# A four-layer fused kernel: the inputs of its state-space scan are computed in another order and form

### What does this kernel compute?

```python
# B=4, S=256, D=256 tokens x; ctx (4,256,128)
x = x + ssm(ctx, z=layernorm(x))           # state-space scan, 256 channels, 16 states
x = x + transformer_block(layernorm(x))    # attention, 16 heads, and 8 experts, top 2
x = x + einsum('bln,bmn->blm', layernorm(x), softmax(energy(ctx)))
x = x + bit_linear_ffn(layernorm(x))

# ssm, the part that matters here
u = silu(conv1d(in_proj @ ctx) + conv_b)
dt_lo, Bm, Cm = split(x_proj @ u)          # 8, 16 and 16 rows
delta = softplus(dt_w @ dt_lo + dt_b)
for each token: state = state * exp(delta * A) + (delta * u) * Bm;  y = sum(state * Cm)
y = (y + D * u) * silu(z)

# softmax(energy(ctx)) of the third line: query and key are projections of ctx
energy = query @ key.T;  attention = softmax(energy)
```

### What was edited?

One projection makes B and C (twice, on rows 0 to 63) and dt (rows 64 to 71) in two banks, half by half as u comes; one copy brings all of it to SBUF. The row of B is made from two fp32r pieces (high and low) instead of three bf16 pieces; its weights are picked by constant index, so TensorE's loop over the states is unrolled. Softplus comes ahead of four of the eight exponentials of the later softmax; the other four follow the first decays. That softmax is kept in x_hat, normalised on GpSimd behind the scan's first product, and transposed after the scan. The correction of softplus moves from GpSimd to VectorE. z is normalised inside eight silu instructions. The blank rows of x_rows are written behind C's rows 4 to 11.

```diff
@@ sync
-            sp.wait_ge(pool_m, POOL_M[("blank",)])
-            for e in range(E):
-                sp.dma_start(x_rows[e * CAP:e * CAP + P, :], blank[:, e % 3, :]).then_inc(ld_rows, 16)
-                sp.dma_start(x_rows[e * CAP + P:e * CAP + CAP, :].rearrange("(a p) d -> p a d", p=P),
-                             blank[:, 0:1, :].to_broadcast([P, NT - 1, DX])).then_inc(ld_rows, 16)
             sp.wait_ge(act_m, ACT_M[("bc",)])
             sp.dma_start(bc_all, bc_s).then_inc(bc_out, 16)
...
                 sp.dma_start(c_row[:, n % 2, :], bc_all[NS + n].partition_broadcast(P)).then_inc(c_in[n % 2], 16)
+                if 4 <= n < 4 + E:
+                    e = n - 4
+                    sp.wait_ge(pool_m, POOL_M[("blank",)])
+                    sp.dma_start(x_rows[e * CAP:e * CAP + P, :], blank[:, e % 3, :]).then_inc(ld_rows, 16)
+                    sp.dma_start(x_rows[e * CAP + P:e * CAP + CAP, :].rearrange("(a p) d -> p a d", p=P),
+                                 blank[:, 0:1, :].to_broadcast([P, NT - 1, DX])).then_inc(ld_rows, 16)
@@ gpsimd
-            p1 = du[:].rearrange("p a (t n) -> p (a t) n", n=S)
-            pool.wait_ge(dve_m, DVE_M[("inv1",)])
-            pool.tensor_tensor(p1, p1, inv1[:].unsqueeze(2).to_broadcast([P, NT, S]), ALU.mult).then_inc(pool_m, 1)
-
-            for h in range(EH):
-                pool.wait_ge(act_m, ACT_M[("relu", h)])
-                pool.wait_ge(dve_m, DVE_M[("err_t", h)])
-                pool.tensor_tensor(weighed[:, h, :], weighed[:, h, :], drive[:, h, :], ALU.subtract).then_inc(pool_m, 1)
+            pool.wait_ge(ld_small, 7 * 16)
+            pool.tensor_copy(rows_f[:], rows_s[0:64, :]).then_inc(pool_m, 1)
...
             weigh(0, 0, 0, True)
+            pool.wait_ge(dve_m, DVE_M[("inv1",)])
+            pool.tensor_tensor(x_hat[:], x_hat[:], inv1[:].unsqueeze(2).to_broadcast([P, NT, S]), ALU.mult).then_inc(pool_m, 1)
             weigh(1, 1, 0, False)
@@ scalar
-            for c in range(2):
-                act.wait_ge(pe_m, PE_M[("dt", c)])
-                act.activation(dt_lo[:, 512 * c:512 * c + 512], ps[0:DR, 2 + c, :], ACT.Copy).then_inc(act_m, 1)
+            act.wait_ge(pe_m, PE_M[("bc", 1)])
+            act.activation(bc_f, ps[0:64 + DR, 0:2, :].rearrange("p c t -> p (c t)"), ACT.Copy).then_inc(act_m, 1)
...
-            act.wait_ge(dve_m, DVE_M[("neg1",)])
-            for t in range(NT):
-                if t == NT // 2:
-                    act.wait_ge(dve_m, DVE_M[("rest1",)])
-                    act.activation(bc_s, ps[0:2 * NS, 0:2, :].rearrange("p c t -> p (c t)"), ACT.Copy).then_inc(act_m, 1)
-                act.activation(du[:].rearrange("p a t -> p (a t)")[:, t * S:(t + 1) * S], bank(4 + t // 2, t % 2 * S, t % 2 * S + S),
-                               ACT.Exp, bias=neg1[:, t:t + 1], accum_out=sum1[:, t:t + 1]).then_inc(act_m, 1)
+            def raised(tiles):
+                for t in tiles:
+                    act.activation(x_hat[:, t, :], bank(4 + t // 2, t % 2 * S, t % 2 * S + S), ACT.Exp, bias=neg1[:, t:t + 1],
+                                   accum_out=sum1[:, t:t + 1]).then_inc(act_m, 1)
...
+            act.wait_ge(dve_m, DVE_M[("neg1",)])
+            raised(range(NT // 2, NT))
...
-            for b in range(B):
-                act.wait_ge(pe_m, PE_M[("p1T", b)])
-                act.activation(att1[:, :, b, :], bank(4 + b).rearrange("p (h m) -> p h m", h=2), ACT.Copy).then_inc(act_m, 1)
...
             act.activation(duT, ps[:, 6:8, :].rearrange("p c t -> p (c t)"), ACT.Copy).then_inc(act_m, 1)
+            raised(range(NT // 2))
...
-            act.wait_ge(dve_m, DVE_M[("ln_z",)])
-            act.activation(z[:], z[:], ACT.Silu).then_inc(act_m, 1)
+            act.wait_ge(dve_m, DVE_M[("shift",)])
+            for t in range(NT):
+                last = act.activation(z[:, t // 2, t % 2, :], x_tok[:, t, :], ACT.Silu, scale=rstd[:, t:t + 1], bias=shift1[:, t:t + 1])
+            last.then_inc(act_m, 1)
...
+            for b in range(B):
+                act.wait_ge(pe_m, PE_M[("p1T", b)])
+                act.activation(att1[:, :, b, :], bank(4 + b).rearrange("p (h m) -> p h m", h=2), ACT.Copy).then_inc(act_m, 1)
@@ tensor
-            pe.wait_ge(act_m, ACT_M[("u", 1)])
-            for first, (lo, hi) in ((2, (96, 96 + DR)), (0, (0, 96))):
+            for h in range(EH):
+                pe.wait_ge(act_m, ACT_M[("u", h)])
                 for c in range(2):
-                    for h in range(EH):
-                        last = mm(ps[0:hi - lo, first + c, :], xproj_s[:, h, lo:hi], u[:, h, c * 512:c * 512 + 512], h == 0, h == 1)
-                    last.then_inc(pe_m, 1)
+                    last = mm(ps[0:64 + DR, c, :], xproj_s[:, h, 32:96 + DR], u[:, h, c * 512:c * 512 + 512], h == 0, h == 1)
...
-                    last = mm(bank(2 + c), rows_s[:, bass.ds(n, 1)].to_broadcast([96, P]), bc_parts[:, c * 512:c * 512 + 512])
+                    last = mm(bank(2 + c), rows_f[:, n:n + 1].to_broadcast([64, P]), bc_parts[:, c * 512:c * 512 + 512])
...
-            with pe.Fori(1, NS // 2) as j:
+            for j in range(1, NS // 2):
...
+            pe.wait_ge(pool_m, POOL_M[("norm1",)])
+            for b in range(B):
+                for t in range(2):
+                    for nh in range(2):
+                        last = pe.transpose(bank(4 + b, nh * S + t * P, nh * S + t * P + P), x_hat[:, 2 * b + t, nh * P:nh * P + P],
+                                            ident_s[:])
+                last.then_inc(pe_m, 1)
@@ vector: six passes that split B and C into three bf16 pieces, and eight that normalise z, become
+            dve.wait_ge(act_m, ACT_M[("bc",)])
+            dve.tensor_copy(bc_parts[:], bc_f[0:64]).then_inc(dve_m, 1)
+            dve.wait_ge(dve_m, DVE_M[("high",)])
+            dve.tensor_tensor(bc_parts[32:64, :], bc_f[32:64], bc_parts[32:64, :].bitcast(F32), ALU.subtract).then_inc(dve_m, 1)
...
+            dve.scalar_tensor_tensor(out=shift1[:], in0=mv[:, :, 0], scalar=-1.0, in1=rstd[:], op0=ALU.mult, op1=ALU.mult).then_inc(dve_m, 1)
...
+                dve.tensor_tensor(weighed[:, h, :], weighed[:, h, :], drive[:, h, :], ALU.subtract).then_inc(dve_m, 1)
...
+            dve.wait_ge(act_m, ACT_M[("p1", NT // 2 - 1)])
+            dve.reciprocal(inv1[:], sum1[:]).then_inc(dve_m, 1)
```

### What did one profiled run look like?

One profiled execution on the slowest core, in us unless ns is written; L12 is line 12 of the kernel. 1 busy time (PEld: TensorE's weight loads), 2 busy tenths in 40 slices (PEclk: granted clock), 3 DMA queues, 4 the chain that ended last, 5 costly groups with the idle time before them and its releaser, 6 DMA issues.

```text
span 704.8 us, 9008 instructions
## 1 busy us (share of the span) xinstructions
PE 589.1 (84%) x2873; PEld 408.1 (58%) x2877; DVE 433.0 (61%) x818; ACT 323.1 (46%) x725; POOL 278.6 (40%) x254
## 2 busy tenths in 40 slices
PE   6868999982889999999999997209999999817875
PEld 3234555532767888788788876204666666515343
DVE  4898999978656756865694632401454222267894
ACT  4686888873256125514532554003333333202785
POOL 2045888863354434434533540380244333201120
PEclk9857999995899999999999999558999999958897
DMA  8992222243000010001000069231111111030000
GB/s 308 319 292 100 89 89 89 89 149 139 40 2 1 1 60 0 0 0 60 0 0 0 1 242 419 93 105 30 31 46 48 47 45 47 27 126 0 1 31 30
DMA packets 20460, 56.33 MB, mean 80 GB/s; under 512 B 2792, under 2 KB 12912, under 8 KB 18256
## 3 DMA queue, kind: packets, MB, share of 16 engines
q1 hardware_dynamic: 17840, 48.87, 20.1%
q0 software_dynamic: 2592, 7.11, 3.2%
HBM read 41.21 MB, written 14.76 MB: 79 GB/s over the span
## 4 chain that ended last, share of the span: by engine, by line
PE 50%; issue 14%; DVE 12%; POOL 12%; ACT 6%; DMA 4%; POOLq 0%; SPq 0%; DVEq 0%; ACTq 0%
PE ps L823 46%; POOL probs L481 5%; POOL qT L474 4%; POOL x_rows L510 2%; DMA bc_all<-b_row 2%; PE ps L1145 1%; DVE drive L1263 1%; DVE stats L1238 1%; DVE g_h L1727 1%; DVE hid_f L1754 1%; POOL kT L474 1%; PE ps L1106 1%; DVE var L1245 1%; DMA w_all<-y_rows 1%; ACT hid_r L795 0%
## 5 line engine op out<-in xcount | busy, mean ns | idle before, releaser
L823 PE MATMUL ps<-w_all,x_blk 128*128 (+1 forms) x184 | 85.6, 609 | 0.7 <-ACT x_blk L754 0.7
L481 POOL TENSOR_TENSOR probs<-probs,row_inv 128x256 f32<-128x256 f32 x64 | 52.6, 843 | 76.5 <-DVE row_inv L1426 76.5
L455 POOL TENSOR_TENSOR weighed<-state,c_row 128x1024 f32<-128x1024 f32 x30 | 70.3, 2364 | 27.0 <-PE ps L823 14.7
L1327 DVE TENSOR_TENSOR_SCAN state<-decay,ps 128x1024 f32<-128x1024 f32 x32 | 71.5, 2274 | 6.2 <-PE ps L823 3.2
L523 POOL DMA_INDIRECT y_rows<-y_blk,goal x23 | 28.3, 1230 | 93.9 <-DVE y_blk L1678 50.5
L686 ACT ACTIVATE probs<-ps,neg_max 128x256 f32<-128x256 f32 (+1 forms) x128 | 52.0, 423 | 27.6 <-DVE neg_max L1421 27.5
L823 PE MATMUL ps<-weighed,ident_s 128*128 128x512 f32 x128 | 62.0, 608 | 2.5 <-DVE weighed L1355 2.2
L474 POOL TENSOR_TENSOR qT<-rope_a,rope_b 128x512 f32<-128x512 f32 x32 | 40.8, 1276 | 49.1 <-DVE rope_b L1412 49.1
L823 PE MATMUL ps<-kT,qT 128*128 128x128 f32 (+1 forms) x256 | 57.9, 350 | 2.2 <-POOL qT L474 2.2
L823 PE MATMUL ps<-wo_s,oT 128*128 128x256 f32 x256 | 57.7, 380 | 0.8 <-ACT oT L713 0.8
L1686 DVE TENSOR_TENSOR hid_m<-gate_a,ps 128x512 f32<-128x512 f32 x23 | 15.8, 687 | 63.7 <-PE ps L823 63.7
(11 more groups left out here) (295 smaller groups left out, 1341.5 us busy)
## 6 DMA issues: line engine op xcount, KB each, us to landing
w_all<-in_experts SPq DMA_DIRECT2D x8, 1536.0 KB, 11.9
c_row<-bc_all SPq DMA_DIRECT2D x16, 512.0 KB, 3.6
x_rows<-blank SPq DMA_DIRECT2D x8, 903.0 KB, 10.8
wq_s<-in_wq SPq DMA_DIRECT2D x1, 2048.0 KB, 10.7
l_raw<-in_gate1T SPq DMA_DIRECT2D x2, 1024.0 KB, 13.0
wo_s<-in_wo SPq DMA_DIRECT2D x1, 2048.0 KB, 7.7
w_all<-y_rows SPq DMA_DIRECT2D x4, 512.0 KB, 5.2
x_rows<-blank SPq DMA_DIRECT2D x8, 129.0 KB, 11.5
```

Source lines behind the costliest of these rows:

```text
L455: pool.tensor_tensor(weighed[:, h, :], state[:, 2 * k + h, :], c_row[:, k, :], ALU.mult)\
L481: last = pool.tensor_tensor(part, part, row_inv[:, p % 2, 2 * q:2 * q + 2].unsqueeze(2).to_broadcast([P, 2, hi - lo]), ALU.mult)
L823: return pe.matmul(dst, lhsT, rhs, start=start, stop=stop, skip_group_check=True)
L1327: dve.tensor_tensor_scan(state[:, 2 * k + h, :], decay[:, h, :, :].rearrange("p b s -> p (b s)"), pair(h), 0.0, ALU.mult, ALU.add).then_in ...
```

### How long did it take before?

| what | before |
|---|---|
| median of three runs | 706.43 us (705.77 to 709.5) |
| the profiled execution's own time | 706.62 us |
| span of the trace | 704.8 us |
| busy PE / DVE / ACT / POOL | 589.1 / 433.0 / 323.1 / 278.6 us |
| part up to the end of the scan's products | about 156 of 704.8 us |
| 0 to 27.60 us: PE, DVE, ACT, POOL busy; granted TensorE clock | 20.79, 15.31, 14.02, 4.05; 1.00 |
| 27.60 to 44.80 us | 10.63, 16.89, 15.62, 6.27; 0.70 |
| 44.80 to 56.30 us | 8.77, 11.40, 5.31, 3.20; 0.50 |
| 64.70 to 104.00 us (in the scan) | 39.28, 38.01, 32.19, 31.33; 1.00 |

### Did it help?

Run time went down by 1.5%.

The changed kernel takes 696.81 us (median of four runs, 696.49 to 699.91) against 707.96 us before (four runs, 705.77 to 710.05): 11.15 us less, ratio 0.9851 with a 95% interval of 0.9812 to 0.9890. The profiled execution took 696.74 us, its span is 694.9 us against 704.8.

What follows compares the result with a forecast made beforehand. Until the scan is under way, a chain of small TensorE, VectorE and ScalarE pieces, then the copy of B and C to HBM, was taken as the bound. 706.4 - 11 + 3 = 698.4, called 698 us, range 691 to 704.

Steps and rivals of the forecast that it cites:

- The lead: Ahead of the second state's scan: earlier copy of B and C and shorter softplus path start that scan about 11 us earlier.
- The 2 us charged for the blank rows' transfers: In the scan: queue turns with blanks need up to 7.0 us for eight states; slack hides part, 2 us charged.
- a turn of the queue for C's row: Transfer queue in the scan: one turn was said to take 3.0 us (6.11 for two), up to 7.0 with blanks.
- The 4.0 us read for a pair of blanks: Transfer queue: a pair of blank-row transfers was said to hold it about 4.0 us, from (44.79 - 12.78) / 8.
- Nothing was charged for B's row product: In the scan: B's row product takes 0.59 us a state, VectorE sets the pace, so fp32r was charged nothing.
- the forecast's 5.6 us: In the scan: the remaining 78.98 us for 14 states was read as 5.6 us a state.
- The charge of 3 us behind the lead: From the scan on: 3 us added, made of 2 us for the blanks and 1 us for the softmax's later work.
- The 1 us charged for the softmax's late normalisation, transposes and copies: GpSimd's normalisation inside the scan, and transposes and copies behind it, were charged 1 us together.

### Why was the prediction right, and where its steps were not?

It said 698 us with a range of 691 to 704, as the sum of 11 us won ahead of the scan and 3 us lost behind it. The kernel takes 696.81 us. That is 11.15 us less than the median of 707.96 us of the kernel before in the same comparison, and the profiled spans differ by 9.9 us; the forecast was 8 us less, from 706.4.

**The main cause stands, and it is two things that only work together.** Before, the second state's scan could not start before two things were there: the copy of B and C, which lay behind sixteen blank-row transfers and landed at 56.3 us, and the inputs from softplus, ready at 53.2 us. The change brings both forward, and the second scan starts at 50.19 instead of 62.38 us. With the blank rows put back in front and all else of the change kept, it started at 62.41 us and the kernel took 713.85 us, slower than before (ratio 1.0095, 1.0058 to 1.0132). With the blank rows moved alone, it started at 59.31 us and the kernel took 706.62 us (ratio 0.9998). One part alone brought 0 and 3.1 us at the start of the scan, both together 12.2.

**The lead was placed well.** The first decay was put near 41 us and came at 40.44; du's second half near 43 and it ended at 42.7; the second scan near 51 and it came at 50.19. The forecast of "about 11 us" was 1.2 us short. A part of the lead is VectorE no longer being held up by GpSimd: with softplus's two correction passes put back on GpSimd, a VectorE pass beside them took 2.42 instead of 1.23 us and the second scan came 1.4 us later, counted from the copy of B, C and dt. By the Trainium skill, "SBUF — State Buffer", section "Who interferes with whom", a VectorE instruction with two SBUF inputs and a GpSimd instruction that reads SBUF contend for a shared port; the trace agrees.

**The 2 us charged for the blank rows' transfers was wrong.** The step was that a turn of the queue for C's row takes 3.0 us, from a row of 6.11 us for two, and 7.0 us with blanks. That row is a group: it runs from the first issue to the end of the second and holds the wait between them. One issue of C's row takes 0.32 us, each blank's 0.43 us. The 4.0 us read for a pair of blanks held waits too: ahead of the scan, one blank row's issue alone took from 0.4 to 8.6 us. C's rows land later (median 5.0 instead of 3.6 us inside the scan), which the slack of the double buffer hides: in the kernel before with the blanks moved into the scan, a state took 5.80 us as without them.

**Nothing was charged for B's row product, and that was the real loss.** The step was that VectorE sets the pace of the scan, so a costlier product is free. VectorE did set it, at 5.80 us a state (the forecast's 5.6 us, a stretch of TensorE's chain divided by 14, was low), but TensorE had little slack below it. After the change a state takes 6.07 us, on TensorE, which makes 3.8 of the 4.2 us lost in the scan. With two bf16 pieces instead of two fp32r pieces it took 5.95 us, and with those bf16 pieces on 96 partitions instead of 64 it took 5.80 again; rolling the loop up changed nothing at 64 partitions (5.95). So the fp32r format costs 0.12 us a state and the narrower product 0.15. TensorE's own time for a state fell by more in that last step, from 5.95 to 5.66 us: with the row on 96 partitions its slack under the 5.80 was 0.14 us. By the Trainium skill, "TensorEngine Tiling (Array Packing)", section "Key Properties", changing the tiling mode drains TensorE, and under "Available Configurations" 64 rows are a mode of their own. The trace agrees in that the loss lies around the product and not only in it: of the 0.29 us, 0.09 is in the sums ahead of it, 0.09 in the product and 0.10 in the sums behind it. That the product on 64 partitions changes the mode, and that a drain is what costs the time, no run shows; the traces show only the later starts.

**Two errors cancelled.** The charge of 3 us behind the lead met a loss of 4.2 us in the scan, and the 1.9 us that came back in the attention, where TensorE rose from 0.50 of its clock after 3.9 us instead of 5.8, were not foreseen. That the sum came within 2 us is in part luck: two kernels whose only difference is TensorE's loop over the states took 26.5 and 29.7 us for the stretch in which the 1.9 us came back. The 1 us charged for the softmax's late normalisation, transposes and copies is not visible as such: the row of B leaves about 0.5 us of the loss in the scan, which it shares with a half of the product with D that the change moved there (VectorE waits 0.56 us for TensorE behind it), and behind the scan the first layernorm waits, before as after, until GpSimd has subtracted wq's high part (148.10 + 8.85 = 156.95 us, and the pass in front of the square root ends at 156.98). That wait also explains why the start of the attention moves by 7.9 us although the scan's result is added 9.7 us earlier (147.67 against 157.33).

### What carries over to other kernels?

Where two chains end within a few microseconds of each other, price each alone and then both: here moving a transfer brought 3.1 us at the scan's start, shortening the arithmetic nothing, and both 12.2. Before a product in the middle of full-height ones is called free because another engine sets the pace, look at how much slack TensorE has below that pace: here it was 0.14 us a state (5.66 under 5.80), and a product on 64 partitions took the pace over. Filling it up with zeros to 96 took 0.29 us off TensorE's time and 0.15 us off the state, because VectorE then set the pace again. An engine that catches up shows a shorter period than the loop has: read the period on the engine that sets the pace, and over many turns. A group in a timeline that counts several issues includes the waits between them; take the time of one from a line that stands alone.

### What did the runs show that was not expected?

A matmul on fewer partitions was the dearer one: with the same bf16 data and the same 512 columns, the pair of products on 64 partitions held back the next product by 0.53 us and on 96 partitions by 0.44, and TensorE needed 5.95 against 5.66 us for a state.

A microsecond won early is not always one at the end. The kernel before with its blank rows moved started the attention 3.07 us earlier and ended 0.6 us earlier (span 704.2 against 704.8), having taken 47.4 instead of 45.6 us for the routing, at a granted clock of 0.59 instead of 0.62, and 1.4 us more up to the first oT. Over ten executions its median was 706.62 us against 706.59.
